# All five engines of a six-sublayer transformer kernel issue their work in another order

## The edit

The same calls stand in each of the five lists, each once, in another order. No operation, buffer or semaphore is changed. Among the first loads, the second half of `x` and the context come ahead of the small columns. The later loads are ordered anew, the 1 MB of retention weights earlier and some projection weights later. On GpSimd two sets of constants come first. On VectorE and ScalarE the roundings of the expert weights are dealt out otherwise, and the retention's ternary weights are made earlier. On TensorE neighbouring calls change places throughout.

```diff
 @block.sync
     rec.load(sp, 1)
+    rec.load(sp, 0)
+    c.load_piece(sp, CTX)
     c.load_columns(sp)
-    rec.load(sp, 0)
     c.load_piece(sp, WK)
-    c.load_piece(sp, CTX)
     c.load_piece(sp, WK + 1)
     c.load_piece(sp, WV)
...
+    c.load_piece(sp, FFN_IN)
+    ret.load_weights(sp)
     c.load_rows(sp)
...
 @block.gpsimd
+    gqa.pool_masks(pool)
+    ret.pool_zero(pool)
     c.pool_identity(pool)
...
 @block.scalar
...
+    moe.act_weight(act, 7, cross)
+    moe.act_weight(act, 8, cross)
+    moe.act_weight(act, 9, cross)
+    moe.act_weight(act, 10, cross)
+    gqa.act_exp(act, 4, 0)
     gqa.act_queries(act, 5)
     gqa.act_probs(act, 3, 0)
     gqa.act_probs(act, 3, 1)
-    gqa.act_exp(act, 4, 0)
...
 @block.vector
...
     c.norm_stats(dve, 0, 4)
+    c.lo(dve, MOE)
     c.norm_apply(dve, 0, 4)
     ffn.dve_argument(dve, 1, 0)
     gqa.dve_x(dve, 0)
-    c.lo(dve, MOE + 1)
-    c.lo(dve, MOE + 2)
     ffn.dve_activation(dve, 1, 0)
...
     ret.dve_x(dve, 1)
-    c.lo(dve, MOE + 3)
-    c.lo(dve, MOE + 4)
     gqa.dve_max(dve, 0)
...
     gqa.dve_queries(dve, 1)
+    c.lo(dve, MOE + 1)
     gqa.dve_reciprocal(dve, 0)
     ret.dve_mask(dve, 1, 0)
     gqa.dve_max(dve, 1)
-    c.lo(dve, MOE + 5)
-    c.lo(dve, MOE + 6)
     ret.dve_mask(dve, 1, 1)
...
-    c.lo(dve, MOE + 7)
...
     ret.dve_add(dve, 1)
     c.norm_stats(dve, 1, 4)
...
+    gqa.dve_add(dve, 0)
+    c.lo(dve, MOE + 2)
+    c.lo(dve, MOE + 3)
+    gqa.dve_reciprocal(dve, 2)
...
+    c.lo(dve, MOE + 4)
+    gqa.dve_max(dve, 3)
...
+    c.lo(dve, MOE + 5)
+    gqa.dve_rotate(dve, 5)
+    gqa.dve_add(dve, 1)
+    c.lo(dve, MOE + 6)
...
+    c.lo(dve, MOE + 7)
+    gqa.dve_queries(dve, 5)
     c.lo(dve, MOE + 8)
     c.lo(dve, MOE + 9)
+    c.lo(dve, MOE + 10)
+    gqa.dve_reciprocal(dve, 4)
...
+    moe.dve_x(dve, 0)
...
+    c.lo(dve, MOE + 11)
+    c.lo(dve, MOE + 12)
+    c.lo(dve, MOE + 13)
     gqa.dve_reciprocal(dve, 6)
```

More of the change, by code:

```diff
@@ L1734, in _ @@
         c.load_piece(sp, WV + 3)
+        c.load_piece(sp, WQ[0])
         c.load_piece(sp, WK + 3)
-        c.load_piece(sp, WQ[0])
+        c.load_piece(sp, WQ[2])
+        c.load_piece(sp, WQ[1])
+        c.load_piece(sp, WQ[3])
+        c.load_piece(sp, FFN_IN)
+        ret.load_weights(sp)
         c.load_rows(sp)
-        c.load_piece(sp, WQ[1])
+        c.load_piece(sp, WO[1])
+        c.load_piece(sp, FFN_IN + 3)
+        c.load_piece(sp, FFN_IN + 2)
+        c.load_piece(sp, FFN_IN + 1)
@@ L1739, in _ @@
         c.load_tables(sp)
[L1740 to L1746, removed]
+        c.load_piece(sp, GK_CTX)
+        c.load_piece(sp, FFN_IN + 4)
+        c.load_piece(sp, WO[0])
+        c.load_piece(sp, FFN_IN + 5)
+        c.load_piece(sp, GQ[2])
         c.load_piece(sp, GV_CTX)
-        c.load_piece(sp, GK_CTX)
@@ L1749, in _ @@
-        c.load_piece(sp, FFN_IN + 5)
+        c.load_piece(sp, GV)
+        c.load_piece(sp, GQ[0])
         c.load_piece(sp, GK)
         c.load_piece(sp, WO[2])
[L1752 to L1756, removed]
         c.load_piece(sp, WO[3])
+        c.load_piece(sp, MOE)
         c.load_piece(sp, MOE + 1)
+        c.load_piece(sp, GQ[1])
         c.load_piece(sp, GQ[3])
-        c.load_piece(sp, GQ[2])
@@ L1761, in _ @@
-        c.load_piece(sp, GQ[1])
         ret.load_projection(sp, 1)
-        c.load_piece(sp, MOE)
+        c.load_piece(sp, MOE + 6)
+        c.load_piece(sp, MOE + 3)
+        ret.load_projection(sp, 2)
         ret.load_projection(sp, 0)
[L1765 to L1768, removed]
         c.load_piece(sp, MOE + 5)
         ret.load_projection(sp, 3)
+        c.load_piece(sp, MOE + 2)
+        c.load_piece(sp, MOE + 4)
@@ L1826, in _ @@
         c.norm_pow(pool, 1, 4)
+        gqa.pool_rms(pool, 2)
+        gqa.pool_rms(pool, 3)
         gqa.pool_probs(pool, 2)
+        gqa.pool_rms(pool, 4)
+        moe.pool_constants(pool)
         gqa.pool_rotate(pool, 4)
@@ L1873, in _ @@
         cross.pe_job(pe, 8)
-        cross.pe_scores(pe, 0)
         c.norm_transpose(pe, 1, 1, 1)
         cross.pe_queries(pe, 1)
+        cross.pe_scores(pe, 0)
         cross.pe_job(pe, 9)
         cross.pe_job(pe, 10)
+        cross.pe_job(pe, 11)
         cross.pe_queries(pe, 2)
-        cross.pe_job(pe, 11)
+        cross.pe_transpose(pe, 0)
+        cross.pe_scores(pe, 1)
         cross.pe_job(pe, 12)
+        cross.pe_mix(pe, 0)
+        cross.pe_queries(pe, 3)
+        cross.pe_scores(pe, 2)
         cross.pe_job(pe, 13)
[L1883 to L1887, removed]
         cross.pe_job(pe, 14)
-        cross.pe_queries(pe, 4)
-        cross.pe_transpose(pe, 1)
         cross.pe_job(pe, 15)
         cross.pe_scores(pe, 3)
-        gqa.pe_job(pe, 0, cross, ffn)
-        cross.pe_transpose(pe, 2)
+        cross.pe_transpose(pe, 1)
+        cross.pe_queries(pe, 4)
         cross.pe_mix(pe, 1)
         cross.pe_project(pe, 0)
-        cross.pe_queries(pe, 5)
+        cross.pe_scores(pe, 4)
+        cross.pe_transpose(pe, 2)
+        ret.pe_total(pe, cross)
+        gqa.pe_job(pe, 0, cross, ffn)
         cross.pe_mix(pe, 2)
         cross.pe_project(pe, 1)
-        cross.pe_scores(pe, 4)
+        cross.pe_queries(pe, 5)
         cross.pe_transpose(pe, 3)
@@ L2069, in _ @@
         c.hi(act, WQ[0])
+        c.norm_hi(act, 0, 1, 0)
         c.hi(act, WQ[1])
-        c.norm_hi(act, 0, 1, 0)
+        c.hi(act, WQ[2])
         cross.act_job(act, 4)
+        cross.act_queries(act, 0)
         cross.act_job(act, 5)
-        cross.act_job(act, 6)
[L2075 to L2079, removed]
+        c.hi(act, WQ[3])
+        c.norm_hi(act, 1, 1, 1)
+        cross.act_queries(act, 1)
+        cross.act_job(act, 8)
+        cross.act_exp(act, 0)
+        cross.act_job(act, 6)
         cross.act_job(act, 7)
-        cross.act_job(act, 8)
+        cross.act_job(act, 9)
+        cross.act_job(act, 11)
         cross.act_job(act, 10)
-        cross.act_job(act, 9)
-        cross.act_exp(act, 0)
-        cross.act_job(act, 11)
+        cross.act_probs(act, 0)
         cross.act_queries(act, 2)
-        cross.act_job(act, 13)
-        cross.act_probs(act, 0)
+        c.hi(act, GK_CTX)
         cross.act_exp(act, 1)
         cross.act_job(act, 12)
+        ret.act_magnitudes(act)
+        cross.act_exp(act, 2)
         cross.act_queries(act, 3)
-        ret.act_decay(act)
-        c.hi(act, GK_CTX)
-        cross.act_exp(act, 2)
-        cross.act_probs(act, 1)
-        cross.act_job(act, 15)
-        cross.act_queries(act, 4)
-        c.hi(act, GV_CTX)
-        c.hi(act, GK)
-        cross.act_exp(act, 3)
-        cross.act_probs(act, 2)
+        cross.act_job(act, 13)
+        cross.act_job(act, 15)
+        cross.act_probs(act, 1)
+        c.hi(act, GV_CTX)
+        cross.act_queries(act, 4)
+        cross.act_exp(act, 3)
+        c.hi(act, GK)
+        cross.act_probs(act, 2)
+        ret.act_decay(act)
         c.hi(act, GV)
+        cross.act_job(act, 14)
+        cross.act_exp(act, 4)
+        cross.act_probs(act, 3)
+        cross.act_queries(act, 5)
         gqa.act_key_squares(act, 0)
-        cross.act_job(act, 14)
-        ret.act_magnitudes(act)
-        cross.act_queries(act, 5)
-        cross.act_probs(act, 3)
-        cross.act_exp(act, 4)
         gqa.act_weight(act, 0, cross)
@@ L2111, in _ @@
         cross.act_probs(act, 4)
+        cross.act_queries(act, 6)
+        ffn.act_round_x(act, 0)
         gqa.act_keys(act, 0, cross)
-        ffn.act_round_x(act, 0)
-        cross.act_queries(act, 6)
         ffn.act_gate(act, 0, 0)
@@ L2146, in _ @@
         gqa.act_value(act, 3, cross)
+        ffn.act_linear(act, 1, 0)
         gqa.act_x(act, 0)
-        ffn.act_linear(act, 1, 0)
-        moe.act_weight(act, 3, cross)
         ffn.act_tanh(act, 1, 0)
-        gqa.act_key_squares(act, 4)
         ffn.act_gate(act, 1, 1)
         ffn.act_square(act, 1, 1)
+        gqa.act_key_squares(act, 4)
         gqa.act_squares(act, 0, cross)
+        ffn.act_linear(act, 1, 1)
         ffn.act_tanh(act, 1, 1)
-        ffn.act_linear(act, 1, 1)
+        gqa.act_squares(act, 1, cross)
         gqa.act_keys(act, 4, cross)
+        gqa.act_value(act, 5, cross)
         ffn.act_round_out(act, 1)
-        gqa.act_value(act, 5, cross)
-        gqa.act_squares(act, 1, cross)
+        moe.act_weight(act, 2, cross)
         gqa.act_queries(act, 0)
+        gqa.act_squares(act, 2, cross)
         ret.act_x(act, 1)
-        moe.act_weight(act, 4, cross)
-        gqa.act_squares(act, 2, cross)
         ret.act_v(act, 1)
         gqa.act_exp(act, 0, 0)
+        gqa.act_queries(act, 1)
         ret.act_qk(act, 1)
-        gqa.act_queries(act, 1)
         gqa.act_exp(act, 0, 1)
+        gqa.act_squares(act, 3, cross)
+        gqa.act_exp(act, 1, 0)
+        gqa.act_exp(act, 1, 1)
+        gqa.act_queries(act, 2)
+        ret.act_square(act, 1)
+        gqa.act_probs(act, 0, 0)
+        gqa.act_probs(act, 0, 1)
+        moe.act_weight(act, 3, cross)
+        gqa.act_queries(act, 3)
+        gqa.act_x(act, 1)
```

(179 more changed lines are left out.)

256 lines of the change are left out of this document (107 added, 149 removed).

## The computation

```python
x = x + L0_attn(layernorm(x))          # gated linear recurrence: a scan over the tokens
x = x + L0_xattn(layernorm(x), ctx)    # 16 heads of 128, keys and values from ctx
x = x + L0_ffn(layernorm(x))           # fp8 feed-forward, hidden 1024, gelu in bf16
x = x + L1_attn(layernorm(x))          # retention, 16 heads of 16, ternary weights
x = x + L1_xattn(layernorm(x), ctx)    # 16 query heads, 4 key heads, rms norm, rope, 256 keys
x = x + L1_ffn(layernorm(x))           # mixture of experts: top 4 of 16, and a shared one
```

## The kernel as it stood

| | |
|---|---|
| median of 3 runs | 260.85 us (260.43 to 261.53) |
| profiled execution | 260.92 us, span of its slowest core 259.2 us |
| spans of the 8 cores | 254.7 to 259.2 us |
| TensorE (PE) busy | 216.5 us, 84% of the span |
| VectorE (DVE) busy | 205.8 us, 79% |
| ScalarE (ACT) busy | 143.8 us, 55% |
| GpSimd (POOL) busy | 91.8 us, 35% |
| chain of waits that ended last | PE 38%, DVE 33%, issue 17%, POOL 5%, ACT 4%, DMA 1% |
| mean granted TensorE clock, 8 cores | 0.961 to 0.973 |

### One profiled run, no edit

One profiled execution on the slowest core, in us unless ns is written; L12 is line 12 of the kernel. 1 busy time (PEld: TensorE's weight loads), 2 busy tenths in 40 slices (PEclk: granted clock), 3 DMA queues, 4 the chain that ended last, 5 costly groups with the idle time before them and its releaser, 6 DMA issues.

```text
span 259.2 us, 5353 instructions; the slowest of 8 cores (254.7 to 259.2 us)
## 1 busy us (share of the span) xinstructions
PE 216.5 (84%) x1960; PEld 167.1 (64%) x1960; DVE 205.8 (79%) x409; ACT 143.8 (55%) x346; POOL 91.8 (35%) x109
## 2 busy tenths in 40 slices
PE   0759997998989899894679988998889989969990
PEld 0525865887878688651358665566668777759870
DVE  2548999847789899779899988967797996674993
ACT  4677557799758682565259708653648543112410
POOL 2400072112920255305265370695345441020420
PEclk9999999999999999989599999999999999988997
DMA  5999680896840045007500420000070000000000
GB/s 121 309 329 250 207 298 1 271 293 251 268 199 0 0 151 198 4 0 233 232 3 0 130 115 4 1 0 0 3 243 3 0 4 0 0 3 4 17 6 20
DMA packets 8665, 27.02 MB, mean 104 GB/s; under 512 B 1088, under 2 KB 1856, under 8 KB 8512
## 3 DMA queue, kind: packets, MB, share of 16 engines
q1 hardware_dynamic: 8640, 26.68, 31.2%
HBM read 26.42 MB, written 0.26 MB: 103 GB/s over the span
## 4 chain that ended last, share of the span: by engine, by line
PE 38%; DVE 33%; issue 17%; POOL 5%; ACT 4%; DMA 1%; SPq 0%; DVEq 0%; ACTq 0%; POOLq 0%
PE ps L76 6%; PE ps L77 5%; PE ps L78 5%; PE ps L660 4%; PE ps L1480 4%; DVE oss_weights_then_experts L268 4%; PE ps L1464 4%; DVE x_residual L1697 3%; DVE keys_and_tables L1402 3%; POOL small L286 2%; PE ps L642 2%; PE ps L520 1%; DMA x_residual<-in_x 1%; ACT oss_keys_values_then_gqa L1417 1%; PE ps L966 1%
## 5 line engine op out<-in xcount | busy, mean ns | idle before, releaser
L76 PE MATMUL ps<-xT_parts,oss_weights_then_experts 128*128 128x128 f16 x184 | 33.1, 224 | 1.5 <-DVE work L493 1.5
L77 PE MATMUL ps<-xT_parts,oss_weights_then_experts 128*128 128x128 f16 x184 | 33.0, 224 | 0.0
L78 PE MATMUL ps<-xT_parts,oss_weights_then_experts 128*128 128x128 f16 x184 | 33.0, 224 | 0.0
L268 DVE SCALAR_TENSOR_TENSOR oss_weights_then_experts<-staging_ring,oss_weights_then_experts 128x768 f16<-128x768 f32 (+1 forms) x23 | 29.1, 1287 | 3.2 <-ACT oss_weights_then_experts L257 3.2
L286 POOL TENSOR_TENSOR small<-small,neghalf 128x1 f32<-128x1 f32 x12 | 7.4, 616 | 56.2 <-DVE small L281 56.2
L257 ACT ACTIVATE oss_weights_then_experts<-staging_ring 128x768 f16<-128x768 f32 (+1 forms) x23 | 20.3, 916 | 8.4 <-PE ps L660 4.6
L613 POOL TENSOR_TENSOR work<-work,small 128x512 f32<-128x512 f32 x8 | 9.9, 1244 | 36.4 <-DVE small L608 36.4
L1431 POOL TENSOR_TENSOR oss_keys_values_then_gqa<-oss_keys_values_then_gqa,keys_and_tables 128x1024 f32<-128x1024 f32 x8 | 15.8, 1973 | 19.8 <-DVE keys_and_tables L1426 19.8
L76 PEld LDWEIGHTS ps<-xT_parts,oss_weights_then_experts 128*128 128x128 f16 x184 | 18.5, 100 | 2.6 <-DVE work L493 2.3
L1417 ACT ACTIVATE oss_keys_values_then_gqa<-ps,keys_and_tables 128x256 f32<-128x256 f32 x32 | 17.7, 568 | 2.9 <-DVE keys_and_tables L1406 2.8
L1662 POOL TENSOR_TENSOR retention_then_experts<-gqa_weights,retention_then_experts 128x512 f16<-128x512 f32 (+1 forms) x10 | 10.1, 1014 | 25.7 <-ACT retention_then_experts L1656 25.5
(11 more groups left out here) (258 smaller groups left out, 701.2 us busy)
## 6 DMA issues: line engine op xcount, KB each, us to landing
staging_ring<-in_piece SPq DMA_DIRECT2D x22, 512.0 KB, 7.9
staging_ring<-in_piece SPq DMA_DIRECT2D x17, 384.0 KB, 5.5
gqa_weights<-in_piece SPq DMA_DIRECT2D x8, 512.0 KB, 8.2
oss_weights_then_experts<-in_piece SPq DMA_DIRECT2D x4, 512.0 KB, 9.8
gqa_weights<-in_ret_weights SPq DMA_DIRECT2D x1, 1024.0 KB, 15.0
x_residual<-in_x SPq DMA_DIRECT2D x2, 128.0 KB, 3.0
ctxT_raw<-in_piece SPq DMA_DIRECT2D x1, 256.0 KB, 6.3
out<-x_residual SPq DMA_DIRECT2D x2, 128.0 KB, 1.7
```

Of the source, the lines that this page charges most:

```text
L76: nc.tensor.matmul(out, a[0], b[0], start=start, stop=False, skip_group_check=True)
L77: nc.tensor.matmul(out, a[0], b[1], start=False, stop=False, skip_group_check=True)
L78: return nc.tensor.matmul(out, a[1], b[0], start=False, stop=stop, skip_group_check=True)
L268: self.nc.vector.scalar_tensor_tensor(out=self.parts[i][1], in0=self.slot(i), scalar=WS if i != CTX else 1.0, in1=self.parts[i][0], op0=AL ...
```

## A guess before measuring

The prediction took VectorE to set the pace from 120 to 140 us, with TensorE starving. From 260.85 us it took off 2.3 us for moved roundings and 0.2 us for first loads: about 258.4 us, between 254.5 and 263.0.

## On the chip

The edit saved 7.2% of the run time.

| | before | after |
|---|---|---|
| median of 4 runs | 260.65 us (260.43 to 261.53) | 242.23 us (241.21 to 242.64) |
| ratio | | 0.928, 95% interval 0.9245 to 0.9318 |
| mean span of the 8 cores of the profiled execution | 256.4 us | 238.0 us |
| VectorE busy | 205.8 us | 192.2 us |
| TensorE busy | 216.5 us (84%) | 212.7 us (88%) |

The change made the kernel 7.2% faster: 18.4 us, where 2.3 to 2.5 us were forecast. Over all four executions the kernel after measures 238.5 us, so a difference from it of a few microseconds is uncertain by about 0.5 us.

The account below looks back on a forecast made before the run.

Parts of the forecast that it names:

- VectorE sets the pace from 120 to 140 us: From 120 to 140 us VectorE is busy 18.08 of 20 us, TensorE only 13.39 us, so VectorE limits there.
- Five roundings leave the crowded stretch, half of their 4.5 us comes back: Five low parts move behind sequence 1's retention output, freeing about 4.5 us of VectorE; half given back, gain 2.3 us.
- The first loads are worth little: From 8 to 16 us DMA is 0.96 busy; x for sequence 0 comes slightly earlier, an estimated 0.2 us.
- The way to the other side: Low-part blocks and four ScalarE roundings stop the grouped-query loop; two 2.7 us blocks give about 264 us; slower: chance 0.25.

## Afterwards

### Why the prediction was wrong

**The main cause.** The reordering took away overlaps in which VectorE stands still behind GpSimd. Before, instructions of VectorE with all operands in SBUF lost 19.4 us in overlaps with GpSimd's (mean of the cores), one of them 2.67 us; after, 5.0 us. Seven GpSimd operations were cut to 8 columns in both orders, which leaves most of their work out and nearly all such overlaps away. The order of before then took 242.1 us and that of after 236.8 us, mean of the cores at the full clock: of the 18.4 us between the orders 5.3 us are left, so about 13 us hang on these GpSimd operations. In the order of before VectorE's lost time fell by 18.2 us with them. The cuts shorten GpSimd's own time on the path as well, but that was little: on the chain of waits that ended last the seven operations took 1.9 us in the kernel before and none after, while VectorE's lost time took 8.7 us and 2.3 us. A chain is one path, so these figures rank the two causes and don't divide the 13 us between them. In the order of after all the cuts together gave 1.2 to 1.7 us. What makes up the 5.3 us that are left was not separated.

**VectorE sets the pace from 120 to 140 us: right, but the busy time was read as work, and the gain was looked for there alone.** The prediction took 18.08 of 20 us as a load that only moving instructions could lighten. From 119.7 to 125.4 us three gelu steps of 0.29 to 0.43 us took 1.22 to 1.39 us each, 2.7 us more in all, while GpSimd rotated keys and queries. This is the step that failed: every duration in the sum was taken as fixed, and the order of GpSimd's list was never laid beside VectorE's. VectorE's lost time, 19.4 us before and 5.0 us after in SBUF alone, stood in the sum at nothing. Nor does the gain come from that stretch alone. By the add of sequence 1's feed-forward the kernel after is 7.1 us ahead, from there to the add of that sequence's retention it gains 6.2 us more, and behind it 5.1 us (mean of the cores).

The Trainium skill, page "SBUF — State Buffer", section "SBUF: two separate sides", says that VectorE and GpSimd share one pair of SBUF ports as an exclusive lock, which whoever starts first keeps for its whole instruction; on VectorE's side an instruction takes part if it has two inputs in SBUF or runs in a mode that uses two ports. The trace agrees: a low part of 1.20 us, with two inputs in SBUF, began behind GpSimd's mask product and took 3.86 us, to 1.08 us past its end, while VectorE instructions with an operand in PSUM, 88 of them in such overlaps, lost 0.04 us at most. It differs for GpSimd's operations on four columns: they take 1.0 us, and VectorE instructions with two inputs in SBUF that began beside one lost 0.04 us at most; here the measurement decides. By that rule the prediction could have listed the overlaps of the trace before, but not where they would fall after.

**Five roundings leave the crowded stretch, half of their 4.5 us comes back: right in kind, mis-sized.** With the roundings of experts 1 to 6 put back ahead of the retention output in the new order, the kernel took 241.5 instead of 238.0 us, or 238.5 by more executions: 3.0 to 3.5 us, where 2.3 us were forecast. So 1.0 to 1.5 us of the 4.5 us are given back, not half. The count was short as well: a seventh low part, expert 7's, stood there too and also leaves, and it took 2.29 us instead of 0.95. But the moved roundings are no gain by themselves. With only the roundings moved, the old order took 264.6 us, 8.0 us slower, since expert 8's load stood in the queue ahead of expert 4's and waited for a low part that now came at 150 us; with the matching loads it took 260.8 us, still 4.2 us slower, with ScalarE 5.3 us before a weight that had not landed.

**The first loads are worth little: true of the first ones, and not of those behind them.** The recurrence's scan ends at 22.6 instead of 23.2 us, mean of the cores; 0.2 us were forecast, and how much of the 0.6 us reaches the end was not measured. The later loads must match the compute lists: with the early load order of before put back, the kernel after took 260.8 us, 22.8 us more, with ScalarE 13.7 us before the retention weights. The prediction named these loads nowhere.

**The way to the other side, blocks of three low parts on the serial loop: part of it happened and was outweighed.** Low parts lie on the chain of the kernel after from 149 to 169 us, and the step between the fourth and the fifth grouped-query add grew from 9.6 to 12.0 us. That those are cause and effect was not tested. Even both forecast losses of 2.7 us together would have been less than half of the 13 us.

**The clock followed.** In the kernel before every core spent 6.8 to 13.7 us at the lower level (1.2 GHz) between 106 and 132 us, where TensorE had been starved: busy 0.86 of 4 us from 120 to 124 us on the slowest core. In the kernel after, five cores spent nothing there and three 3.4 us, although TensorE still starves at times (14.38 of 20 us busy from 100 to 120 us). It is part of what the shorter stretches gave; its share was not measured apart.

### What to carry to other kernels

Before a busy engine is called loaded, compare each instruction with the fastest of its kind: where VectorE works in SBUF alone, a row several times too long may be waiting inside its busy time, and a GpSimd row that began before it and overlaps it is the first suspect. An order is then better when GpSimd's long SBUF operations run beside VectorE instructions with an operand in PSUM, or beside reductions and reciprocals, which lost 0.04 us at most here. Calls can't be moved in one list only: a load queue in order, its slots and the first reader of what it brings have to move together. Here four runs that moved only a part of them lost between 4.2 and 22.8 us.

### What was not expected of the hardware

The length of the delay goes by the GpSimd operation and not by the VectorE instruction. In the traces of the two kernels, all cores, 214 VectorE instructions with all operands in SBUF lost more than 0.15 us. Each began while a GpSimd operation ran, and each lost what that operation still had to run, less 0.10 to 0.26 us. The 232 that began before the GpSimd operation they overlap lost 0.04 us at most. One of 128x2 elements that takes 0.16 us elsewhere took 1.20 us in the kernel before. Timeline of VectorE, then of GpSimd:

```profile
184.51 1.20 DVE L1406 TENSOR_TENSOR keys_and_tables<-keys_and_tables 128x2 f32<-128x2 f32 x1
```

```profile
183.80 1.90 POOL L1431 TENSOR_TENSOR oss_keys_values_then_gqa<-oss_keys_values_then_gqa,keys_and_tables 128x1024 f32<-128x1024 f32 x1 [5.13 <-DVE keys_and_tables L1426]
```

Two kinds of overlap cost VectorE nothing that can be seen. Its reductions, reciprocals and statistics of the normalisation lost 0.04 us at most, 112 times with at least 0.3 us of a GpSimd operation on 128 columns or more still to run. And beside GpSimd operations on one to four columns its other SBUF instructions lost 0.04 us at most, 78 times with at least 0.3 us still to run; all 214 delays fall to operations on 128 columns or more. So the size of a GpSimd operation counts, and not only its time.

VectorE lost 21 us in overlaps in a kernel with a mean span of 256 us, whose chain of waits shows GpSimd with 5%: no view of waits lists it, since it is counted as VectorE's busy time.
